# A cross-attention kernel: bias units 2048 columns wide, half of the columns summed in SBUF

## The chip, the cores and the metric

The kernel runs on one core of a Trainium2 chip. Its time is the device time of one execution in microseconds (us). The runs of the kernel before took 2287.95, 2289.59 and 2296.54 us, median 2289.59. The engines are TensorE (PE; PEld is its weight load), VectorE (DVE), ScalarE (ACT), GpSimd (POOL) and SyncE (SP), which here only issues DMAs.

## The reference

Four layers of cross-attention with four batch items, then one layer of self-attention and one of experts. The cross-attention does nearly all of the work. Per layer and item, with F = 128 query rows, T = 2048 context columns, 16 heads and K = 32 hidden units of a bias network on `dist`, a 128 x 2048 array:

```
hbias = jax.nn.relu(dist[..., None] @ Wth + bth)
qs_bias = (hbias @ Wto + bto)[..., 0]
logits = jnp.einsum('btnh,bfnh->bnft', k, q)
logits = logits + bias + qs_bias[:, None]
w = jax.nn.softmax(logits, axis=-1)
out = jnp.einsum('bnft,btnh->bfnh', w, v)
```

So one bias row block (128 x 2048) is needed per layer and item, shared by the 16 heads: 32 units `relu(dist * Wth[k] + bth[k])`, each weighted by `Wto[k]`, and their sum plus the mask.

## The kernel before, in words

After a prologue of some 150 us, the cross-attention runs as 16 steps, one for each layer and item, of 16 heads (slots j = 0 to 15) each. The five engines have programs of their own, which meet at semaphores; the order on each is that in which the code is written. The work of head j in a step:

- PE computes the scores (`scores`) into `ps_s`, four banks of PSUM, in two halves of 1024 columns.
- DVE adds the bias row block (`bias[:, par]`, SBUF) to each half and takes the row extremum on the way (the `tensor_tensor_reduce` of `body`, L615), writes `probs[:, j % 2]`, and from the two extrema makes `negmax` (L618). The first of them waits for `lower_part`, that is until POOL is done with the head before the last, whose buffer it overwrites.
- ACT takes the exponential of `probs` in place (L499).
- POOL splits the result in two 16-bit parts (`parts_of`): a CAST to the upper part (L265), then a subtraction for the lower part (L269), both over 2048 columns. It waits for the exponential. Other POOL work stands between heads: `add_pair` (L283), `base` (L288, L290), `root` (L275), the mask row (L314) and, once a layer, the diagonal matrices (L306).
- SP issues the transposing DMAs of both parts; three heads later PE mixes them with the context (`mix`).

Beside this, each step but the last makes the bias row block of the next step. It has 64 bias units per step, of 1024 columns each: unit m belongs to hidden unit k = m % 32, first the 32 units of columns 0 to 1023, then the 32 of columns 1024 to 2047. ACT makes a unit (`unit_of`, L469) in one of four buffers; one of two engines adds it to the running sum `ps_g` (two PSUM banks, 1024 columns). For six of the 32 hidden units (`BY_TENSOR`, in both halves, so 12 units a step) that is PE, with two float32 matmuls by a diagonal matrix (L386); for the other 52 it is DVE with one instruction, unit times weight plus `ps_g` (L568). The first unit of a half takes the mask row (SBUF) in place of `ps_g`; the last one writes to `bias[:, 1 - par]`. One semaphore, `bias_added`, counts all the adds in order, and each add waits for the one before it. In a slot ACT makes two units before its exponential and two after it; DVE adds two after `negmax`, does the small work of the slot (`x_t`, `f_t`, moments, normalising), adds two more, and then does other small work (`x_all`, `add_head` L584, `q_t` L664).

The prologue makes the first bias row block in another way: units of 2048 columns on ACT (L922), summed by DVE in SBUF (L954).

Of the kernel before, what the change touches and what calls it, by code (L numbers as in the profile page):

```python
# [109 lines left out]
def cross_attention(nc, a, top, mem, sem, sbuf, psum, g_):  # L110
# [13 lines left out]
    unit = sbuf(mem, "unit", [128, 4, T // 2])  # L124
# [43 lines left out]
    diag_ready, opened = sem("diag_ready"), sem("opened")  # L168
# [23 lines left out]
    def at(s, per, off):  # L192

        return s * per + off

# [16 lines left out]
    def _(sp):  # L212
# [8 lines left out]
        def body(kind, s, par):  # L221
# [16 lines left out]
            for j in range(NH):  # L238
                turn(kind, s, j, 0)
                if j == 8 and s + 2 < STEPS:  # L240

                    sp.wait_ge(bias_added, at(s, UNITS, K + 1))
# [16 lines left out]
    def _(pool):  # L259
# [32 lines left out]
        def body(kind, s, par):  # L292
            for j in range(NH):
# [7 lines left out]
                if j == 0 and kind != LAST and (kind == FIRST or (s + 1) % B == 0):  # L301

                    if kind != FIRST:
                        pool.wait_ge(bias_added, at(s, UNITS, 0))
# [20 lines left out]
    def _(pe):  # L325
# [52 lines left out]
        def add_unit(kind, s, m):  # L378

            half, k = m // K, m % K  # L380
            if half == 0 and k == BY_TENSOR[0]:
                pe.wait_ge(diag_ready, (s + 1) // B + 1)
            pe.wait_ge(unit_ready, at(s, UNITS, m + 1))
            pe.wait_ge(bias_added, at(s, UNITS, m))
            for lo in (0, 512):
                mm = pe.matmul(ps_g[:, lo:lo + 512], diag[:, BY_TENSOR.index(k), :], unit[:, m % 4, lo:lo + 512],  # L386
                               start=False, stop=True, skip_group_check=True)
            mm.then_inc(bias_added, 1)
# [53 lines left out]
        def body(kind, s, par):  # L442
            for j in slots(kind):
                if j < NH:
                    scores(kind, s, j)
                    if kind != LAST and 4 * j in BY_TENSOR:
                        add_unit(kind, s, 4 * j)
# [13 lines left out]
    def _(act):  # L461
        def unit_of(kind, s, par, m):

            if kind != FIRST or m >= 4:
                act.wait_ge(bias_added, at(s, UNITS, m - 3))
            half, k = (m // K) % 2, m % K
            lo = (par if m >= UNITS else 1 - par) * T + half * (T // 2)
            to = s + 2 if m >= UNITS else s + 1
            act.activation(unit[:, m % 4, :], side[:, lo:lo + T // 2], ACT.Relu,  # L469
# [16 lines left out]
        def body(kind, s, par):  # L486
            if kind == FIRST:
                for m in range(2):
                    unit_of(kind, s, par, m)
            for j in slots(kind):  # L490
                more = kind != LAST

                if more:
                    for m in (4 * j + 2, 4 * j + 3):
                        unit_of(kind, s, par, m)
# [18 lines left out]
                if more and (j < NH - 1 or s + 2 < STEPS):  # L514
                    if j == NH - 1:
                        act.wait_ge(side_next, at(s, 16, 16))
                    for m in (4 * j + 4, 4 * j + 5):
                        unit_of(kind, s, par, m)
# [10 lines left out]
    def _(dve):  # L529
# [25 lines left out]
        def add_unit(kind, s, par, m):  # L555

            half, k = m // K, m % K
# [878 lines left out]
```

## Time and profile before

| | before |
|---|---|
| median of three runs | 2289.59 us |
| the profiled execution, own time | 2292.3 us |
| its span, first to last instruction | 2290.3 us |
| busy share of the span: PE, DVE, ACT, POOL | 90%, 85%, 83%, 76% |
| prologue and first step's lead | until about 148 us |
| the 15 steps that make bias units | about 148 to 1993 us |
| last step, self-attention, experts | the rest |

The profile is of one execution, about 2.7 us longer than the median of the runs. Engine shares over the whole span mix the steps with the prologue and the end, where other things wait; so a stretch of steps is read by itself, from 600 to 1200 us. The lists of instruction groups give busy time, count and mean; one head in order of time shows what follows what.

### The profile page before, as it was taken

To read this page: it belongs to the slowest core of one execution; us is meant where nothing else is said; L and a number is where in the kernel's file an instruction comes from. 1 tells how busy PE (TensorE), PEld (TensorE's weight loads), DVE (VectorE), ACT (ScalarE), POOL (GpSimd) and SP (SyncE) were. 2 spreads that over 40 slices of the span, in tenths; PEclk is the share of its full clock that TensorE was granted. 3 is DMA by queue.
4 is the path that set the end of the run, shared out by engine and by line. 5 is a ranking of instruction groups with operands and counts; after the bars stand their busy time and mean duration, and the time that the engine had idled before them with its cause. 6 is when DMAs were issued, how large, how long until landed. Compare 5 with 4: busy or idle time off the path is not lost. (4 is left out here: it accounts for less than half of the span.)

```text
span 2290.3 us, 34951 instructions
## 1 busy us (share of the span) xinstructions
PE 2064.8 (90%) x12577; PEld 1372.9 (60%) x12577; DVE 1948.9 (85%) x3211; ACT 1905.2 (83%) x2201; POOL 1730.6 (76%) x733
## 2 busy tenths in 40 slices
PE   3769999999999999999999999999999999987689
PEld 3745656665656566565656565656565565655576
DVE  6989998999999999999999999999999999842541
ACT  5879989999989999999999899999999999732253
POOL 3438978888888888898888888888888888887200
PEclk8679999999999999999999999999999999998779
DMA  6748888888888988888888988888888878787300
GB/s 217 251 114 177 169 168 143 169 157 189 160 174 172 169 169 161 170 175 175 157 178 154 184 154 169 157 174 176 176 171 165 175 134 156 143 144 136 83 1 5
DMA packets 1100895, 359.05 MB, mean 157 GB/s; under 512 B 1075310, under 2 KB 1087284, under 8 KB 1092404
## 3 DMA queue, kind: packets, MB, share of 16 engines
q1 hardware_dynamic: 1096316, 356.61, 77.1%
q8 instruction: 101, 1.65, 0.3%
q10 hardware_dynamic: 4408, 0.22, 0.1%
q14 instruction: 70, 0.57, 0.1%
HBM read 75.47 MB, written 12.85 MB: 39 GB/s over the span
## 5 line engine op out<-in xcount | busy, mean ns | idle before, releaser
L469 ACT ACTIVATE unit<-side,gw_all 128x1024 f32<-128x1024 f32 x960 | 1135.0, 1234 | 4.2 <-PEq L683 3.0
L269 POOL TENSOR_TENSOR part<-probs,part 128x2048 f16<-128x2048 f32 x256 | 1047.1, 4090 | 20.5
L568 DVE SCALAR_TENSOR_TENSOR ps_g<-unit,gw_all,ps_g 128x1024 f32<-128x1024 f32 x720 | 925.7, 1286 | 63.0 <-PE ps_g L386 16.7
L372 PE MATMUL ps_u<-probs_t,ctx_h 128*128 128x256 f16 x6144 | 763.1, 275 | 34.3 <-DMA probs_t<-part 34.2
L372 PEld LDWEIGHTS ps_u<-probs_t,ctx_h 128*128 128x128 f16 x6144 | 604.1, 99 | 232.9 <-issue 147.3
L347 PE MATMUL ps_s<-ctx_t,q_t 128*128 128x512 f16 x3072 | 705.5, 379 | 0.0
L499 ACT ACTIVATE probs<-probs,negmax 128x2048 f32<-128x2048 f32 x256 | 512.5, 2002 | 206.3 <-DVE negmax L618 206.3
L265 POOL CAST part<-probs 128x2048 f16<-128x2048 f32 x256 | 484.2, 1891 | 259.0 <-ACT probs L499 258.9
L615 DVE CUSTOM_DVE_ANT_0 probs<-ps_s,bias 128x1024 f32<-128x1024 f32 x512 | 609.6, 1221 | 15.3 <-PE ps_s L347 9.5
L347 PEld LDWEIGHTS ps_s<-ctx_t,q_t 128*128 128x128 f16 x3072 | 300.9, 98 | 311.2 <-issue 3.7
L386 PE MATMUL ps_g<-unit,diag 128*128 128x512 f32 x720 | 356.4, 618 | 97.9 <-DVE ps_g L568 50.6
L386 PEld LDWEIGHTS ps_g<-unit,diag 128*128 128x128 f32 x720 | 129.9, 192 | 242.1 <-issue 126.0
L613 DVE MEMSET pace<- 128x1 f32 x512 | 30.2, 59 | 86.1 <-PE ps_s L347 68.4
L954 DVE SCALAR_TENSOR_TENSOR bias_sum<-first_unit,gw_all,bias_sum 128x2048 f32<-128x2048 f32 x30 | 89.2, 2973 | 4.2 <-ACT first_unit L922 3.3
L283 POOL TENSOR_TENSOR y_acc<-y_acc,y_part 128x256 f32<-128x256 f32 x80 | 83.2, 1040 | 0.0
L397 PE MATMUL ps_m<-w_value,mix_t 128*128 128x128 f32 x512 | 80.1, 280 | 0.6 <-ACT mix_t L524 0.6
L922 ACT ACTIVATE first_unit<-side,gw_all 128x2048 f32<-128x2048 f32 x32 | 67.0, 2099 | 14.4 <-DVE bias_sum L954 14.4
L397 PEld LDWEIGHTS ps_m<-w_value,mix_t 128*128 128x128 f32 x512 | 69.4, 197 | 2.6 <-issue 0.8
L1079 POOL TENSOR_TENSOR rdev<-dev,half 128x4 f32<-128x4 f32 x3 | 3.1, 1019 | 83.0 <-DVE dev L1360 77.9
L408 PE MATMUL ps_m<-x_t,w_score 128*128 128x128 f32 x488 | 64.4, 275 | 0.0
L618 DVE TENSOR_SCALAR negmax<-tops 128x1 f32<-128x1 f32 x256 | 54.8, 214 | 9.2
L524 ACT ACTIVATE mix_t<-ps_u 128x256 f32<-128x256 f32 x128 | 47.4, 370 | 16.3 <-PE ps_u L372 16.3
(196 smaller groups left out, 1329.7 us busy)
## 6 DMA issues: line engine op xcount, KB each, us to landing
side<-in_fside_BxSxS SPq DMA_DIRECT2D x16, 1024.0 KB, 7.1
mask<-in_mask_Bx1x1xS_ff SPq DMA_DIRECT2D x16, 1024.0 KB, 6.2
ctx_h<-ctx_parts SPq DMA_DIRECT2D x15, 1024.0 KB, 6.3
probs_t<-part SPq DMA_TRANSPOSE x512, 4.3
ctx_parts<-ctx_h SPq DMA_DIRECT2D x4, 1024.0 KB, 6.7
score_weights<-w_score SPq DMA_DIRECT2D x4, 1024.0 KB, 4.5
value_weights<-w_value SPq DMA_DIRECT2D x4, 1024.0 KB, 4.8
w<-in_L_ffn_w SPq DMA_DIRECT2D x16, 256.0 KB
```

What stands on the lines that cost most here:

```text
L265: pool.tensor_copy(part[:, j % 2, 0, :], probs[:, j % 2, :]).then_inc(upper_part, 1)
L269: pool.tensor_tensor(part[:, j % 2, 1, :], probs[:, j % 2, :], part[:, j % 2, 0, :], ALU.subtract).then_inc(lower_part, 1)
L283: pool.tensor_tensor(y_acc[:, :, :], y_acc[:, :, :], y_part[:, p % 2, :, :], ALU.add).then_inc(y_added, 1)
L347: mm = pe.matmul(ps_s[:, lo:lo + 512], q_t[:, q_part, j, :], ctx_t[:, c_part, bcol + lo:bcol + lo + 512], start=(q_part, c_part) == (0, 0) ...
L372: mm = pe.matmul(ps_u[:, 0:256], ctx_h[:, own, c_part, k, :], probs_t[:, par, p_part, k, :, :].rearrange("p h f -> p (h f)"), start=k == 0 ...
L386: mm = pe.matmul(ps_g[:, lo:lo + 512], diag[:, BY_TENSOR.index(k), :], unit[:, m % 4, lo:lo + 512], start=False, stop=True, skip_group_che ...
L397: mm = pe.matmul(ps_m[:, i * 128:(i + 1) * 128], mix_t[:, i * 128:(i + 1) * 128], w_value[:, (head + i) % NH, :], start=True, stop=True)
L469: act.activation(unit[:, m % 4, :], side[:, lo:lo + T // 2], ACT.Relu, scale=gw(to, k), bias=gw(to, K + k)).then_inc(unit_ready, 1)
L499: act.activation(probs[:, j % 2, :], probs[:, j % 2, :], ACT.Exp, scale=-1.0, bias=negmax[:, j % 2:j % 2 + 1], accum_out=sums[:, j:j + 1]) ...
L568: dve.scalar_tensor_tensor(out=bias[:, 1 - par, lo:hi] if k == K - 1 else ps_g[:, :], in0=unit[:, m % 4, :], scalar=gw(s + 1, 2 * K + k), ...
L615: dve.tensor_tensor_reduce(probs[:, j % 2, lo:hi], ps_s[:, lo:hi], bias[:, par, lo:hi], -1.0 / Q_UP, HIGH, ALU.add, ALU.min, tops[:, h:h + ...
L954: dve.scalar_tensor_tensor(out=bias[:, 0, :] if k == K - 1 else bias_sum[:, :], in0=first_unit[:, k % 2, :], scalar=gw_all[:, 2 * K + k:2 ...
```

## The change

A bias unit is now 2048 columns wide, and there are 32 per step. ACT makes one with one instruction, in one of two buffers of 2048 columns (the same space as four of 1024). Its first half of columns (h = 0) is added into `ps_g` in PSUM as before, by PE for twelve of the hidden units and by DVE for the other twenty. Its second half (h = 1) is always added by DVE, in SBUF: unit times weight plus `bias[:, 1 - par]`, the upper half of the next step's bias row block, in place. DVE alternates between the two sums. `bias_added` counts DVE's adds alone, and a new semaphore, `tensor_added`, those of PE. There are twelve diagonal matrices per layer where there were six; PE's adds per step stay at twelve, DVE's at 52.

```diff
-UNITS = 2 * K
-BY_TENSOR = tuple(4 * j for j in range(NH) if j % 4)
-NDIAG = len(BY_TENSOR) // 2
+UNITS = K
+BY_TENSOR = tuple(2 * j for j in range(NH) if j % 4)
+NDIAG = len(BY_TENSOR)
...
-    unit = sbuf(mem, "unit", [128, 4, T // 2])
+    unit = sbuf(mem, "unit", [128, 2, T])
...
+    def added(s, m, h):
+        n = sum(1 for k in range(m) for _ in range(2)) + h + 1 - sum(1 for k in BY_TENSOR if k <= m)
+        return s * (2 * UNITS - NDIAG) + n
...
             pe.wait_ge(unit_ready, at(s, UNITS, m + 1))
-            pe.wait_ge(bias_added, at(s, UNITS, m))
+            pe.wait_ge(bias_added, added(s, m - 1, 0))
...
-            if kind != FIRST or m >= 4:
-                act.wait_ge(bias_added, at(s, UNITS, m - 3))
-            half, k = (m // K) % 2, m % K
-            lo = (par if m >= UNITS else 1 - par) * T + half * (T // 2)
+            if m >= 2:
+                act.wait_ge(bias_added, added(s, m - 2, 1))
+                if m - 2 in BY_TENSOR:
+                    act.wait_ge(tensor_added, at(s, NDIAG, BY_TENSOR.index(m - 2) + 1))
+            elif kind != FIRST:
+                act.wait_ge(bias_added, added(s - 1, UNITS - 2 + m, 1))
+            k = m % UNITS
+            lo = (par if m >= UNITS else 1 - par) * T
-            act.activation(unit[:, m % 4, :], side[:, lo:lo + T // 2], ACT.Relu,
+            act.activation(unit[:, m % 2, :], side[:, lo:lo + T], ACT.Relu,
...
-                    for m in (4 * j + 2, 4 * j + 3):
-                        unit_of(kind, s, par, m)
+                    unit_of(kind, s, par, 2 * j + 1)
...
-                    for m in (4 * j + 4, 4 * j + 5):
-                        unit_of(kind, s, par, m)
+                    unit_of(kind, s, par, 2 * j + 2)
...
-        def add_unit(kind, s, par, m):
-            half, k = m // K, m % K
-            if k in BY_TENSOR:
+        def add_half(kind, s, par, m, h):
+            if h == 0 and m in BY_TENSOR:
                 return
-            lo, hi = half * (T // 2), (half + 1) * (T // 2)
+            lo, hi = h * (T // 2), (h + 1) * (T // 2)
             dve.wait_ge(unit_ready, at(s, UNITS, m + 1))
-            if kind != FIRST or m:
-                dve.wait_ge(bias_added, at(s, UNITS, m))
+            if m:
+                dve.wait_ge(bias_added, added(s, m - 1, h))
+                if h == 0 and m - 1 in BY_TENSOR:
+                    dve.wait_ge(tensor_added, at(s, NDIAG, BY_TENSOR.index(m - 1) + 1))
...
-            dve.scalar_tensor_tensor(out=bias[:, 1 - par, lo:hi] if k == K - 1 else ps_g[:, :], in0=unit[:, m % 4, :],
-                                     scalar=gw(s + 1, 2 * K + k), in1=mask[:, lo:hi] if k == 0 else ps_g[:, :],
+            own = bias[:, 1 - par, lo:hi]
+            into = own if h else ps_g[:, :]
+            dve.scalar_tensor_tensor(out=own if m == K - 1 else into, in0=unit[:, m % 2, lo:hi],
+                                     scalar=gw(s + 1, 2 * K + m), in1=mask[:, lo:hi] if m == 0 else into,
                                      op0=ALU.mult, op1=ALU.add).then_inc(bias_added, 1)
...
-                    add_unit(kind, s, par, 4 * j)
-                    add_unit(kind, s, par, 4 * j + 1)
+                    add_half(kind, s, par, 2 * j, 0)
+                    add_half(kind, s, par, 2 * j, 1)
...
-                    add_unit(kind, s, par, 4 * j + 2)
-                    add_unit(kind, s, par, 4 * j + 3)
+                    add_half(kind, s, par, 2 * j + 1, 0)
+                    add_half(kind, s, par, 2 * j + 1, 1)
```

The order on DVE in one head in which PE has an add, before (a row is line, operation, output and inputs by name, shape, and x for repeats; "ISA" is the add of the bias with the row extremum, and its second row reads the extremum out):

```order
L613 MEMSET pace 128x1
L615 ISA probs,tops<-ps_s,bias 128x1024
L615 ISA tops 128x1
L613 MEMSET pace 128x1
L615 ISA probs,tops<-ps_s,bias 128x1024
L615 ISA tops 128x1
L618 TENSOR_SCALAR negmax<-tops 128x1
L568 SCALAR_TENSOR_TENSOR ps_g<-unit,gw_all,ps_g 128x1024 x3
```

And in the changed kernel, such a head on DVE:

```order
L622 MEMSET pace 128x1
L624 ISA probs,tops<-ps_s,bias 128x1024
L624 ISA tops 128x1
L622 MEMSET pace 128x1
L624 ISA probs,tops<-ps_s,bias 128x1024
L624 ISA tops 128x1
L627 TENSOR_SCALAR negmax<-tops 128x1
L577 SCALAR_TENSOR_TENSOR bias<-unit,gw_all,bias 128x1024
L577 SCALAR_TENSOR_TENSOR ps_g<-unit,gw_all,ps_g 128x1024
L577 SCALAR_TENSOR_TENSOR bias<-unit,gw_all,bias 128x1024
```

There are three adds here as before, but the first and the third now take both tensors, the unit and the sum, from SBUF and write to SBUF.

On ACT, from one exponential to the next in an even head, before:

```order
L499 ACTIVATE probs,sums<-probs,negmax 128x2048
L469 ACTIVATE unit<-side,gw_all 128x1024 x2
L524 ACTIVATE mix_t<-ps_u 128x256
L469 ACTIVATE unit<-side,gw_all 128x1024 x2
L499 ACTIVATE probs,sums<-probs,negmax 128x2048
```

And in the changed kernel:

```order
L506 ACTIVATE probs,sums<-probs,negmax 128x2048
L478 ACTIVATE unit<-side,gw_all 128x2048
L530 ACTIVATE mix_t<-ps_u 128x256
L478 ACTIVATE unit<-side,gw_all 128x2048
L506 ACTIVATE probs,sums<-probs,negmax 128x2048
```

Each pair of units has become one instruction over as many columns, in the same place.

## Rows read from the trace of the kernel before

**Rows 1.** Stretch 600 to 1200 us: busy PE, PEld, DVE, ACT, POOL; clock, DMA.

```profile
600.00:1200.00 600.00, 567.12 (x3452) 363.65 (x3451) 559.22 (x930) 555.09 (x604) 514.79 (x212) 0.99 0.85 168
```

**Rows 2.** Groups, 600 to 1200 us: operation, count, busy, mean ns, idle before.

```profile
L469 ACT ACTIVATE unit<-side,gw_all 128x1024 f32<-128x1024 f32 x314 | 371.5, 1234 | 0.1
L269 POOL TENSOR_TENSOR part<-probs,part 128x2048 f16<-128x2048 f32 x79 | 323.2, 4091 | 6.3
L568 DVE SCALAR_TENSOR_TENSOR ps_g<-unit,gw_all,ps_g 128x1024 f32<-128x1024 f32 x234 | 300.9, 1286 | 21.1 <-PE ps_g L386 6.3
...
L265 POOL CAST part<-probs 128x2048 f16<-128x2048 f32 x78 | 147.5, 1891 | 78.2 <-ACT probs L499 78.1
...
L283 POOL TENSOR_TENSOR y_acc<-y_acc,y_part 128x256 f32<-128x256 f32 x24 | 27.4, 1144 | 0.0
...
L664 DVE TENSOR_TENSOR q_t<-ps_m,q_t 128x512 f16<-128x512 f32 x20 | 13.7, 683 | 0.0
...
L314 POOL TENSOR_SCALAR mask<-mask,gw_all 128x2048 f32<-128x2048 f32 x5 | 9.9, 1986 | 0.0
...
L584 DVE SCALAR_TENSOR_TENSOR x_mid<-ps_m,rsum,x_mid 128x128 f32<-128x128 f32 x20 | 7.0, 348 | 0.4
L275 POOL TENSOR_TENSOR sd<-mom,half 128x1 f32<-128x1 f32 x10 | 5.5, 552 | 0.0
...
L288 POOL TENSOR_TENSOR x_mid<-y_acc 128x128 f32<-128x128 f32 x5 | 2.3, 458 | 0.4
...
L306 POOL TENSOR_TENSOR diag<-ident,gw_all 128x128 f32<-128x128 f32 x6 | 2.2, 401 | 0.0
```

**Rows 3.** Waits, 600 to 1200 us: who for whom, us, times, longest.

```profile
ACT probs L499 <- DVE negmax L618: 44.9, 52, 2.0
...
PE ps_g L386 <- ACT unit L469: 19.1, 13, 1.8
```

**Rows 4.** Order of time, 1060 to 1072 us: start, us, engine, instruction.

```profile
1062.81 0.21 DVE L618 TENSOR_SCALAR negmax<-tops 128x1 f32<-128x1 f32 x1
...
1063.06 2.00 ACT L499 ACTIVATE probs<-probs,negmax 128x2048 f32<-128x2048 f32 x1 [0.19 <-DVE negmax L618]
...
1065.29 1.89 POOL L265 CAST part<-probs 128x2048 f16<-128x2048 f32 x1 [1.02 <-ACT probs L499]
...
1067.26 4.09 POOL L269 TENSOR_TENSOR part<-probs,part 128x2048 f16<-128x2048 f32 x1
...
1067.66 0.06 DVE L613 MEMSET pace<- 128x1 f32 x1 [0.32 <-PE ps_s L347]
...
1070.14 0.21 DVE L618 TENSOR_SCALAR negmax<-tops 128x1 f32<-128x1 f32 x1
1070.27 2.17 DVE L568 SCALAR_TENSOR_TENSOR ps_g<-unit,gw_all,mask 128x1024 f32<-128x1024 f32 x1
...
1071.31 1.71 POOL L283 TENSOR_TENSOR y_acc<-y_acc,y_part 128x256 f32<-128x256 f32 x1
```

**Rows 5.** Line 568: count, ns min/median/max, first and last start.

```profile
L568 DVE SCALAR_TENSOR_TENSOR ps_g<-unit,gw_all,mask x30: 1281/2122/2414, 148.4 to 1931.7; 128x1024 f32<-128x1024 f32 x30
L568 DVE SCALAR_TENSOR_TENSOR bias<-unit,gw_all,ps_g x30: 1279/1280/1283, 203.3 to 1988.2; 128x1024 f32<-128x1024 f32 x30
```

**Rows 6.** Order of time in the prologue, 56 to 64 us.

```profile
54.12 6.02 POOL L802 TENSOR_TENSOR ctx_h<-ctx_n,ctx_h 128x2048 f16<-128x2048 f32 x1
...
56.29 6.00 DVE L954 SCALAR_TENSOR_TENSOR bias_sum<-first_unit,gw_all,bias_sum 128x2048 f32<-128x2048 f32 x1
...
60.12 4.01 POOL L792 TENSOR_SCALAR mask<-mask,gw_all 128x2048 f32<-128x2048 f32 x1
```

**Rows 7.** Lines 269, 283 and 922, columns as in rows 5.

```profile
L269 POOL TENSOR_TENSOR part<-probs,part x256: 4063/4090/4112, 156.2 to 2101.1; 128x2048 f16<-128x2048 f32 x128
...
L283 POOL TENSOR_TENSOR y_acc<-y_acc,y_part x80: 717/736/1801, 209.7 to 2105.1; 128x256 f32<-128x256 f32 x80
...
L922 ACT ACTIVATE first_unit<-side,gw_all x32: 2077/2094/2158, 17.9 to 135.3; 128x2048 f32<-128x2048 f32 x32
```

More of the change, by code:

```diff
@@ L240, in body @@
                 if j == 8 and s + 2 < STEPS:
-                    sp.wait_ge(bias_added, at(s, UNITS, K + 1))
+                    sp.wait_ge(bias_added, added(s, 0, 1))
                     b2 = (s + 2) % B
@@ L303, in body @@
                     if kind != FIRST:
-                        pool.wait_ge(bias_added, at(s, UNITS, 0))
+                        pool.wait_ge(tensor_added, at(s, NDIAG, 0))
                     for n in range(NDIAG):
@@ L378, in add_unit @@
         def add_unit(kind, s, m):
-            half, k = m // K, m % K
-            if half == 0 and k == BY_TENSOR[0]:
+            n = BY_TENSOR.index(m)
+            if n == 0:
                 pe.wait_ge(diag_ready, (s + 1) // B + 1)
             pe.wait_ge(unit_ready, at(s, UNITS, m + 1))
-            pe.wait_ge(bias_added, at(s, UNITS, m))
+            pe.wait_ge(bias_added, added(s, m - 1, 0))
             for lo in (0, 512):
-                mm = pe.matmul(ps_g[:, lo:lo + 512], diag[:, BY_TENSOR.index(k), :], unit[:, m % 4, lo:lo + 512],
+                mm = pe.matmul(ps_g[:, lo:lo + 512], diag[:, n, :], unit[:, m % 2, lo:lo + 512],
                                start=False, stop=True, skip_group_check=True)
-            mm.then_inc(bias_added, 1)
+            mm.then_inc(tensor_added, 1)
         def project(kind, s, j):
@@ L445, in body @@
                     scores(kind, s, j)
-                    if kind != LAST and 4 * j in BY_TENSOR:
-                        add_unit(kind, s, 4 * j)
+                    if kind != LAST and 2 * j in BY_TENSOR:
+                        add_unit(kind, s, 2 * j)
                 for i in range(4):
@@ L487, in body @@
             if kind == FIRST:
-                for m in range(2):
-                    unit_of(kind, s, par, m)
+                unit_of(kind, s, par, 0)
             for j in slots(kind):
@@ L553, in moments_of @@
             dve.bn_aggr(mom[:, w, :], st[:, w, :]).then_inc(mom_ready[w], 1)
[L555 to L558 removed]
+        def add_half(kind, s, par, m, h):
+            if h == 0 and m in BY_TENSOR:
                 return
[L560 removed]
+            lo, hi = h * (T // 2), (h + 1) * (T // 2)
             dve.wait_ge(unit_ready, at(s, UNITS, m + 1))
[L562 to L569 removed]
+            if m:
+                dve.wait_ge(bias_added, added(s, m - 1, h))
+                if h == 0 and m - 1 in BY_TENSOR:
+                    dve.wait_ge(tensor_added, at(s, NDIAG, BY_TENSOR.index(m - 1) + 1))
+            else:
+                dve.wait_ge(mask_ready, at(s, 1, 2))
+                if kind == FIRST:
+                    dve.wait_ge(opened, 1)
+            own = bias[:, 1 - par, lo:hi]
+            into = own if h else ps_g[:, :]
+            dve.scalar_tensor_tensor(out=own if m == K - 1 else into, in0=unit[:, m % 2, lo:hi],
+                                     scalar=gw(s + 1, 2 * K + m), in1=mask[:, lo:hi] if m == 0 else into,
                                      op0=ALU.mult, op1=ALU.add).then_inc(bias_added, 1)
@@ L611, in body @@
                         if h == 0 and j == 0 and kind != FIRST:
-                            dve.wait_ge(bias_added, at(s, UNITS, 0))
+                            dve.wait_ge(bias_added, added(s - 1, UNITS - 1, 1))
                         dve.memset(pace[:, h:h + 1], 0.0)
```

6 lines of the change are left out of this document (1 added, 5 removed).

## The prediction

> **What bounds the kernel now.** I read the stretch of steps first, then its groups, its waits, one head in order of time, and last the few instructions that already look like the new ones.
>
> In the stretch from 600 to 1200 us PE is busy 567 of 600 us, DVE 559, ACT 555 and POOL 515, at a granted clock of 0.99 [rows 1]. Four engines are over 85% busy, so no single one has much to give. DVE stands nearest to its limit, as its adds carry 21.1 us of idle ahead of them, of which only 6.3 is a wait for PE [rows 2]: the rest is the small gap ahead of an add that waits for the last one. ACT waits 44.9 us for `negmax` and PE 19.1 us for bias units [rows 3]: both wait for what DVE paces. POOL has 78.2 us of idle ahead of its CAST [rows 2].
>
> The first adds of the 30 half sums start from 148.4 to 1931.7 us [rows 5], which is 29 halves of a step, so a step takes (1931.7 - 148.4) / 14.5 = 123.0 us, 7.69 us a head. There are 15 such steps, and the change touches only those.
>
> **What is removed.** On ACT, 960 units of 1024 columns at 1.23 us [rows 2] become 480 of 2048 at about 2.09 us, the prologue's same instruction [rows 7]: 2 x 1.23 - 2.09 = 0.37 us for each, 11.8 us a step. I cost this at nothing, since ACT waits for DVE already; were ACT the bound, it would be worth up to 15 x 11.8 = 177 us. On DVE the number of adds stays at 52 a step. Alternating between two sums takes away most of the gaps ahead of them, 14.8 us in 600 [rows 2], 3.0 us a step, 45 us in all. I take nothing for that, for the reason that follows. PE's adds stay as many, at the same columns; the wider unit is merely ready later by some 0.9 us, and PE will have slack. The twelve diagonals in place of six are in the POOL term below.
>
> **What is added.** The adds of the second half take unit and sum both from SBUF. In a step there are 32 of them, and the first add of the other half takes the mask, so 33 adds with two SBUF inputs where there were 2 (the mask adds). What such an add costs is seen in the mask adds: alone 1.28 us, like an add with one PSUM input (1.28), but with a median of 2.12 and a maximum of 2.41 [rows 5]. One of them shows why [rows 4]: it starts at 1070.27 while POOL's subtraction runs until 1067.26 + 4.09 = 1071.35, and it ends at 1072.44, that is 1.09 us behind POOL's end. POOL's next instruction starts at 1071.31 and takes 1.71 us where its minimum is 0.72 and its median 0.74 [rows 4, 7]: it got going only at about 1072.28. So they took turns. The subtraction itself was not stretched. The prologue shows the same with longer operands [rows 6]: POOL ends at 60.14, the DVE add that started at 56.29 ends 2.15 us later at 62.29, and POOL's instruction from 60.12 on lasts until 64.13. All 256 subtractions of before stay within 4.06 to 4.11 us [rows 7], so the adds from PSUM do not disturb them.
>
> The Trainium skill says it as a rule (SBUF — State Buffer, section Who interferes with whom): a VectorE instruction with two SBUF inputs and a GpSimd instruction that reads SBUF exclude one another, and the later one stands still until the earlier one is finished. The trace agrees in the turn of 1.09 us above. By that rule the sum is the one below; if the two shared the port by rate it would be the flat price among the rivals.
>
> Since POOL is busy 515 of 600 us [rows 1], nearly always with 2048 columns from SBUF, the new adds will mostly find it taken. Two things follow.
>
> First a floor. In a step POOL does 16 x (1.89 + 4.09) = 95.7 us of CAST and subtraction [rows 2, 4]. Its other work is 5 x 0.74 of `add_pair` [rows 7], 1.99 for the mask, 2 x 0.55 of roots, 2 x 0.46 of `base` (its second instruction has the size of the first) and 12 x 0.40 of diagonals in 4 of 15 steps, 1.3 [rows 2]; together 3.7 + 2.0 + 1.1 + 0.9 + 1.3 = 9.0. The adds hold the port 33 x 1.09 = 36.0 us. The sum is 140.7 us; less about 0.1 us at each of 33 changes of hand, where one start-up lies beside the other's end, 137.4. That is 14.4 us over the step of before, 15 x 14.4 = 216 us.
>
> Then the order in a head, from the end of its last add (call it 0). The subtraction of this head starts and holds the port to about 4.0. DVE does the next `negmax`: from the first pace of rows 4 at 1067.66 to 1070.14 + 0.21 it took 2.69 us. Its first SBUF add then waits for the subtraction, 1.3 us, and ends at 5.1. The exponential and the way to POOL take from 1063.02 (the end of `negmax`) to the start of the CAST at 1065.29, 2.27 us [rows 4], so the CAST can start at 4.96 and does so at 5.1. DVE's PSUM add runs beside it to 6.4, its second SBUF add then waits for the end of the CAST at about 6.9 and ends near 8.0. The closed loop is `negmax` 2.69 + exponential 2.27 + CAST 1.89 + the second add 1.09 = 7.94 us a head, 127.0 us a step. ACT's units lie inside it: one beside the subtraction, one beside the CAST.
>
> On this loop come, per step: what DVE does behind its last add, 4 x 0.68 of `q_t` and 4 x 0.35 of `add_head` [rows 2], 4.1; POOL's 9.0 from above, since it stands between a subtraction and the next CAST; and once the head with the mask, where three adds want the port, so that the third comes only behind the subtraction, 4.0 + 1.09 = 5.0. What DVE does between its adds (normalising, moments) hides in the 0.5 us wait for the CAST or is little more. Sum: 127.0 + 4.1 + 9.0 + 5.0 = 145.1 us a step, 22.1 more than now, 15 x 22.1 = 331 us. POOL's subtraction waits beside the second add and will read about 5.1 us in the profile.
>
> The profiled execution took 2292.3 us, 2.7 more than the median of the runs. So 2292.3 + 331 = 2624 us, and against the median 2621. The floor gives 2292 + 216 = 2508.
>
> **Rivals.**
>
> *Out of step.* If DVE's first SBUF add comes after the CAST has begun, its second one meets the subtraction and waits 4.0 - 1.3 = 2.7 us, and the head takes about 5.0 us longer. For this speaks that the lead of the add over the CAST is near nothing (both at about 5.0), and that the heads differ in their small work. Against it: DVE asks first in a plain head, and a late head is followed by one that is in step again. One head in four would give 145.1 + 4 x 5.0 = 165.1, and 2292 + 15 x 42.1 = 2924 us; one in eight 2774.
>
> *A flat price.* If the turns fall at random and only DVE's time counts, each of the 31 more adds costs the median of the mask add less the usual one, 2.12 - 1.29 = 0.83 us [rows 2, 5]: 31 x 15 x 0.83 = 386 us, 2678. Against it: the mask add always comes at the same place in a head.
>
> *Not slower: the port is free when the adds come.* POOL idles 85 of 600 us [rows 1], and its CAST waits for the exponential; if DVE's adds fell into that idle time, 0.142 x 123.0 = 17.4 us a step, and if POOL's holding were not needed for the whole instruction, the 3.0 us of gaps would come back: 2292 - 45 = 2247 us. The point from which this decides is 33 adds needing no more than those 17.4 us; at 1.09 each they need 36.0, and the mask adds found the port taken in their median.
>
> **How the numbers follow.** The forecast, with its own range from the floor of 2508 to 2700 (a few heads out of step), has 58%. Out of step (one head in eight or more) has 20%, the flat price 17%, the port free 5%. The range of 8 in 10 goes from 2490, a little under the floor, as the overlap at a change of hand is known from few rows, to 2790, just over one head in eight out of step; what is left out is the 5% of the free port, and about half of out of step. Of the 5% I give 3% to faster by over 0.5% and 2% to within 0.5% (about what a measurement can tell from no change); slower has 95%.
>
> **What would show it.** In the profile of the changed kernel: the adds `bias<-unit,gw_all,bias` with a mean of about 2 us and two clusters (near 1.6 and 2.4), where those with `ps_g` stay at 1.29; the subtraction no longer at 4.09 but near 5.1 in most heads; the CAST up by little; units at 2.09 us, 480 of them; steps of about 145 us; PE's busy share in the steps down to about 80%, ACT's to about 75%. If the subtraction stays at 4.09 and the SBUF adds at 1.28, the port is not the cost and the forecast is wrong in its main term. If SBUF adds of over 3 us are common, the heads are out of step.

## The result, and the profile after

The changed kernel takes 2527.32 us (median of four runs, 2527.14 to 2530.6), the kernel before 2291.24 beside it: a ratio of 1.1031, 95% interval 1.1007 to 1.1055. The forecast was 2621 with a range of 2490 to 2790, so the direction and the range held, and the size was forecast at 331 us for a measured 236.

The stretch from 600 to 1200 us of the changed kernel, which answers to [rows 1] (length; busy us of PE, PEld, DVE, ACT, POOL; clock; DMA):

```profile
600.00:1200.00 600.00, 525.26 (x3056) 328.35 (x3055) 590.31 (x831) 467.06 (x399) 539.08 (x193) 0.95 0.76 150
```

DVE is now "busy" 590 of 600 us and POOL 539 (time in which an instruction stands and waits inside the engine counts as busy), while PE and ACT fell to 525 and 467. The groups of the same stretch, which answer to [rows 2], tell that this is not more work:

```profile
L274 POOL TENSOR_TENSOR part<-probs,part 128x2048 f16<-128x2048 f32 x70 | 341.3, 4875 | 5.6
L478 ACT ACTIVATE unit<-side,gw_all 128x2048 f32<-128x2048 f32 x139 | 290.9, 2093 | 77.2 <-DVE bias L577 72.9 <-PE ps_g L391 3.4 <-issue 0.9
L577 DVE SCALAR_TENSOR_TENSOR bias<-unit,gw_all,bias 128x1024 f32<-128x1024 f32 x135 | 282.1, 2090 | 0.0
...
L270 POOL CAST part<-probs 128x2048 f16<-128x2048 f32 x69 | 132.9, 1927 | 54.6 <-ACT probs L506 54.6
...
L577 DVE SCALAR_TENSOR_TENSOR ps_g<-unit,gw_all,ps_g 128x1024 f32<-128x1024 f32 x79 | 101.0, 1278 | 4.2 <-PE ps_g L391 4.2
...
L288 POOL TENSOR_TENSOR y_acc<-y_acc,y_part 128x256 f32<-128x256 f32 x21 | 35.9, 1709 | 0.0
```

The subtraction (L274) takes 4.88 us on the mean where it took 4.09, `add_pair` (L288) 1.71 where it took 1.14. The adds with both tensors in SBUF take 2.09 us, those with `ps_g` 1.28 as ever. The unit of 2048 columns costs 2.09 us, as read from the prologue. The CAST (L270) hardly changed. All adds of the whole trace (count; ns min/median/max; first and last start):

```profile
L577 DVE SCALAR_TENSOR_TENSOR bias<-unit,gw_all,bias x465: 1272/1902/4506, 152.0 to 2222.2; 128x1024 f32<-128x1024 f32 x155
L577 DVE SCALAR_TENSOR_TENSOR ps_g<-unit,gw_all,ps_g x270: 1270/1277/1291, 150.8 to 2212.5; 128x1024 f32<-128x1024 f32 x135
L577 DVE SCALAR_TENSOR_TENSOR ps_g<-unit,gw_all,mask x15: 1281/2283/2302, 148.0 to 2091.3; 128x1024 f32<-128x1024 f32 x15
```

The first adds with the mask, one a step now, start from 148.0 to 2091.3 us, which is 14 steps: 138.8 us a step, where it was 123.0 [rows 5]. 15 x 15.8 = 237 us, so the 15 steps hold the whole loss.

One head in order of time (start, us, engine, instruction):

```profile
1003.78 4.95 POOL L274 TENSOR_TENSOR part<-probs,part 128x2048 f16<-128x2048 f32 x1
...
1007.12 0.21 DVE L627 TENSOR_SCALAR negmax<-tops 128x1 f32<-128x1 f32 x1
...
1007.25 2.56 DVE L577 SCALAR_TENSOR_TENSOR bias<-unit,gw_all,bias 128x1024 f32<-128x1024 f32 x1
...
1009.59 1.96 POOL L270 CAST part<-probs 128x2048 f16<-128x2048 f32 x1 [0.87 <-ACT probs L506]
1009.73 1.28 DVE L577 SCALAR_TENSOR_TENSOR ps_g<-unit,gw_all,ps_g 128x1024 f32<-128x1024 f32 x1
...
1010.92 1.72 DVE L577 SCALAR_TENSOR_TENSOR bias<-unit,gw_all,bias 128x1024 f32<-128x1024 f32 x1
...
1011.63 4.95 POOL L274 TENSOR_TENSOR part<-probs,part 128x2048 f16<-128x2048 f32 x1
```

The subtraction of the head before ends at 1003.78 + 4.95 = 1008.73. DVE's first SBUF add was issued at 1007.25, waits for that end, and is done at 1009.81: 1.08 us behind it. The CAST ends at 1011.55; the second SBUF add, issued at 1010.92, ends at 1012.64, 1.09 us behind the CAST. The next subtraction, issued at 1011.63, takes 4.95 us, 0.86 more than alone. It is the turn of 1.09 us that was read from a mask add [rows 4], twice a head. From 1003.78 to 1016.58 there is no moment without a POOL instruction or an SBUF add.

### The profile page after: what moved, and what is told of

Read it like the earlier page. It is cut to its first block and busy times, and to the rows that moved or that the text cites. A ratio compares the mean times of both kernels' runs of the same rounds, so it can differ in the third digit from the quotient of the medians.

```text
span 2525.3 us, 34660 instructions
## 1 busy us (share of the span) xinstructions
PE 2147.8 (85%) x12577; PEld 1398.0 (55%) x12577; DVE 2280.3 (90%) x3211; ACT 1819.2 (72%) x1721; POOL 2028.4 (80%) x757
## 5 line engine op out<-in xcount | busy, mean ns | idle before, releaser
L274 POOL TENSOR_TENSOR part<-probs,part 128x2048 f16<-128x2048 f32 x256 | 1233.9, 4820 | 20.5
L478 ACT ACTIVATE unit<-side,gw_all 128x2048 f32<-128x2048 f32 x480 | 1004.4, 2093 | 275.9 <-DVE bias L577 257.0
L577 DVE SCALAR_TENSOR_TENSOR bias<-unit,gw_all,bias 128x1024 f32<-128x1024 f32 x465 | 982.5, 2113 | 0.2 <-issue 0.2
L377 PE MATMUL ps_u<-probs_t,ctx_h 128*128 128x256 f16 x6144 | 782.2, 280 | 29.5 <-DMA probs_t<-part 29.3
L377 PEld LDWEIGHTS ps_u<-probs_t,ctx_h 128*128 128x128 f16 x6144 | 616.8, 101 | 254.5 <-issue 161.0
L270 POOL CAST part<-probs 128x2048 f16<-128x2048 f32 x256 | 494.7, 1932 | 198.1 <-ACT probs L506 198.1
L391 PE MATMUL ps_g<-unit,diag 128*128 128x512 f32 x720 | 412.6, 702 | 248.4 <-ACT unit L478 215.8
L391 PEld LDWEIGHTS ps_g<-unit,diag 128*128 128x128 f32 x720 | 141.9, 212 | 419.7 <-ACT unit L478 229.0
L577 DVE SCALAR_TENSOR_TENSOR ps_g<-unit,gw_all,ps_g 128x1024 f32<-128x1024 f32 x270 | 345.1, 1278 | 13.6 <-PE ps_g L391 13.6
L288 POOL TENSOR_TENSOR y_acc<-y_acc,y_part 128x256 f32<-128x256 f32 x80 | 130.8, 1635 | 0.0
L280 POOL TENSOR_TENSOR sd<-mom,half 128x1 f32<-128x1 f32 x31 | 30.4, 981 | 56.0 <-DVE mom L559 56.0
```

What stands on the lines that cost most here:

```text
L270: pool.tensor_copy(part[:, j % 2, 0, :], probs[:, j % 2, :]).then_inc(upper_part, 1)
L274: pool.tensor_tensor(part[:, j % 2, 1, :], probs[:, j % 2, :], part[:, j % 2, 0, :], ALU.subtract).then_inc(lower_part, 1)
L288: pool.tensor_tensor(y_acc[:, :, :], y_acc[:, :, :], y_part[:, p % 2, :, :], ALU.add).then_inc(y_added, 1)
L377: mm = pe.matmul(ps_u[:, 0:256], ctx_h[:, own, c_part, k, :], probs_t[:, par, p_part, k, :, :].rearrange("p h f -> p (h f)"), start=k == 0 ...
L391: mm = pe.matmul(ps_g[:, lo:lo + 512], diag[:, n, :], unit[:, m % 2, lo:lo + 512], start=False, stop=True, skip_group_check=True)
L478: act.activation(unit[:, m % 2, :], side[:, lo:lo + T], ACT.Relu, scale=gw(to, k), bias=gw(to, K + k)).then_inc(unit_ready, 1)
```

## The experiments

Ten kernels ran, called e1 to e10 below. Ratios are to the kernel before, run beside each on the same chip. A head's time is the distance from its `negmax` to the next one, and where heads are compared by number it is the mean of 13 steps.

**Free the port, keep all else (e1).** In the changed kernel the second-half adds take their second tensor from PSUM:

```diff
+            other = into
+            if h and m and FREED(m):
+                other = ps_g[:, :]
+                dve.wait_ge(bias_added, added(s, m, 0))
+                if m in BY_TENSOR:
+                    dve.wait_ge(tensor_added, at(s, NDIAG, BY_TENSOR.index(m) + 1))
...
-                                     scalar=gw(s + 1, 2 * K + m), in1=mask[:, lo:hi] if m == 0 else into,
+                                     scalar=gw(s + 1, 2 * K + m), in1=mask[:, lo:hi] if m == 0 else other,
```

FREED is true of all units here. Expected:

> The changed kernel, but every VectorE add of the second half (except the first, with the mask) takes ps_g in PSUM as its second tensor in place of the bias row in SBUF: as many instructions, columns, units and buffers, one SBUF input each. (The second half's sum is thus left out.) TensorE's add waits for the second-half add of the unit before. Theory 1, the shared port: VectorE's adds with two SBUF inputs and GpSimd's reads take turns, and the step is their sum. Then the adds read 1.28 us, the subtraction 4.09, the step falls from 138.8 to 118-123 us, the time to 2240-2300 us. Theory 2, the coarser hand-over: two buffers of 2048 columns and the alternation make ScalarE, TensorE and VectorE wait for one another. Then the time stays at 2450 us or more. Theory 3, a flat price on VectorE alone: the same time as theory 1, but with the subtraction still near 4.9 us.

Measured: 2291.12 us, ratio to the kernel before 0.9985 (0.9967 to 1.0003). The loss is gone, and nothing is won. In its groups from 600 to 1200 us:

```profile
L479 ACT ACTIVATE unit<-side,gw_all 128x2048 f32<-128x2048 f32 x157 | 327.5, 2090 | 14.2 <-DVE bias L584 13.6
L275 POOL TENSOR_TENSOR part<-probs,part 128x2048 f16<-128x2048 f32 x78 | 319.2, 4093 | 6.2
...
L584 DVE SCALAR_TENSOR_TENSOR bias<-unit,gw_all,ps_g 128x1024 f32<-128x1024 f32 x156 | 199.2, 1280 | 20.9 <-PE ps_g L392 6.0 <-ACT unit L479 1.7 <-DVE ps_g L584 0.5
```

The same adds over the same columns take 1.28 us and the subtraction 4.09. So where the second tensor lies accounts for the whole loss, and the coarser units and buffers cost nothing in sum (theory 2 falls). The subtraction is back at 4.09, so its stretch came from those adds too (theory 3, a price on DVE alone, falls). ACT has 37 us less work here than before (518 of 600 us against the 555 of [rows 1]), and it bought no time, since ACT waits for DVE.

**Free one of the two adds in a head (e2, e3).** The same edit with FREED true of even units (the first SBUF add, e2) or of odd ones (the second, e3).

> As e1_one_input, but only the second-half adds of the even units (the first of the two in a head, which waits for the subtraction) take ps_g in place of the SBUF sum; 17 adds with two SBUF inputs per step are left. Theory 1 as a sum of port time: 137.4 less 16 x 1.09 is 120 us, under VectorE's own pace, so the step is about 123 us and the time 2290-2330 us. Theory 1 as the closed loop (extremum, exponential, CAST, second add): the second add still waits for the CAST, a plain head stays at 7.84 us, the step at about 132 us or more, the time 2420-2480 us. Theory 2: 2480 us or more.

> As e1_one_input, but only the second-half adds of the odd units (the second of the two in a head, which waits for the CAST) take ps_g; 17 adds with two SBUF inputs per step are left. Sum of port time: as e2_first_freed, 2290-2330 us. Closed loop: the add behind the CAST drops out of the loop, which falls to 6.8 us a head, so VectorE's own pace with a wait of about 1.3 us a head for the subtraction is left, 123-128 us a step, 2290-2370 us. Theory 2: 2480 us or more. So e3 below e2 by over 80 us speaks for the loop, equal times for the sum.

Measured: 2440.69 us (ratio 1.0637, 1.0587 to 1.0687) without the first, 2369.5 (1.0327, 1.0279 to 1.0374) without the second. The first unit takes the mask and stays as it was, so e2 leaves 18 adds a step on the port (not the 17 expected) and e3 leaves 17. A sum of port time would have both at 2290 to 2330, and one add of 1.09 us in 15 steps, 16 us, apart; they differ by 71 us. To free the add that waits for the subtraction brings 87 us, to free the one behind the CAST 158. The closed loop had that order, and e2 within its range; e3 came out at the upper end of its range, and the margin of 80 us that was asked for was missed by a little.

Not all of the 71 us is the loop: beside the extra add, a small instruction of DVE meets the subtraction once a step in e2 (last section), and its head 13 takes 8.81 us where that of the changed kernel takes 7.81. A plain head shows the loop by itself. Head 9 takes 7.79 us in the changed kernel, 7.79 without the first add and 6.85 without the second; in the kernel before it took 6.81.

**Take time from POOL that is not in the loop (e4, e5).** The subtraction becomes a second CAST, in the changed kernel (e4) and in the one before (e5):

```diff
-            pool.tensor_tensor(part[:, j % 2, 1, :], probs[:, j % 2, :], part[:, j % 2, 0, :],
-                               ALU.subtract).then_inc(lower_part, 1)
+            pool.tensor_copy(part[:, j % 2, 1, :], probs[:, j % 2, :]).then_inc(lower_part, 1)
```

> The changed kernel, but GpSimd makes the lower part with a second CAST of probs in place of the subtraction (1.89 us and one SBUF input in place of 4.09 and two; the lower part is thus left out). Port time falls by 16 x 2.2 = 35 us a step, from 137.4 to 102. Theory 1 as a sum of port time: VectorE's own pace is left, about 123 us a step, 2290-2330 us. Theory 1 as the closed loop: the subtraction is not in it, the second add still waits for the first CAST, a plain head stays near 7.8 us, the step near 132-136 us, 2430-2490 us. Theory 2 (coarser hand-over): 2500 us or more.

> The kernel before with the same second CAST in place of the subtraction, as a control of e4_light_subtraction. All theories: GpSimd does not set the pace of the steps there, and only 2 adds a step meet it, so 2291 us less at most 30 for the waits of the mask adds and less what the last step, which runs at GpSimd's pace, gives back (16 x 2 us at most): 2230-2291 us.

Measured: 2393.9 us (ratio 1.0439, 1.0386 to 1.0492) for the changed kernel, 2266.35 (0.9883, 0.9832 to 0.9933) for the one before. The control, e5, is where every theory put it. The changed kernel is 133 us faster but still 103 over the kernel before, with port time of only some 102 us a step by the expectation. Its `negmax` in four heads of a row, and then those of the changed kernel:

```profile
975.13 0.21 DVE L626 TENSOR_SCALAR negmax<-tops 128x1 f32<-128x1 f32 x1
...
982.92 0.21 DVE L626 TENSOR_SCALAR negmax<-tops 128x1 f32<-128x1 f32 x1
...
990.71 0.21 DVE L626 TENSOR_SCALAR negmax<-tops 128x1 f32<-128x1 f32 x1
...
998.49 0.21 DVE L626 TENSOR_SCALAR negmax<-tops 128x1 f32<-128x1 f32 x1
```

```profile
1024.72 0.21 DVE L627 TENSOR_SCALAR negmax<-tops 128x1 f32<-128x1 f32 x1
...
1032.52 0.21 DVE L627 TENSOR_SCALAR negmax<-tops 128x1 f32<-128x1 f32 x1
...
1040.39 0.21 DVE L627 TENSOR_SCALAR negmax<-tops 128x1 f32<-128x1 f32 x1
...
1048.26 0.21 DVE L627 TENSOR_SCALAR negmax<-tops 128x1 f32<-128x1 f32 x1
```

The distances are 7.79, 7.79 and 7.78 us with the short second CAST, and 7.80, 7.87 and 7.87 with the subtraction. These are heads 5, 6 and 7. A plain head hardly sees the subtraction, 0.01 to 0.09 us of the 2.2 us by which it was shortened: with the port relieved, the loop of extremum, exponential, CAST and second add sets it. What e4 won in the steps lies in the other heads, where POOL's small work and the mask stand in line behind the subtraction: head 0 takes 8.59 us where it took 10.54, head 12 takes 8.49 for 11.67. So it came in under the 2430 to 2490 of the loop, which had left those heads as they were.

**The same adds without wider units (e6).** In the kernel before, the adds of units 32 to 63 sum in the bias row:

```diff
+            own = bias[:, 1 - par, lo:hi]
+            into = own if half else ps_g[:, :]
-            dve.scalar_tensor_tensor(out=bias[:, 1 - par, lo:hi] if k == K - 1 else ps_g[:, :], in0=unit[:, m % 4, :],
-                                     scalar=gw(s + 1, 2 * K + k), in1=mask[:, lo:hi] if k == 0 else ps_g[:, :],
+            dve.scalar_tensor_tensor(out=own if k == K - 1 else into, in0=unit[:, m % 4, :],
+                                     scalar=gw(s + 1, 2 * K + k), in1=mask[:, lo:hi] if k == 0 else into,
```

> The kernel before, but VectorE's adds of units 32 to 63 (the second half of the columns, in heads 8 to 15) sum in the SBUF bias row instead of ps_g: units stay 1024 columns wide, the order and the count stay. (TensorE's six adds of that half still go to ps_g and so are left out of the result.) 28 adds with two SBUF inputs per step, all in the second eight heads. Theory 1: heads 0 to 7 stay at 7.7 us, heads 8 to 15 need 8 x (5.98 + 0.56 + 3.4 x 1.09), about 10.2 us each, so the step grows by about 20 us, the time to 2500-2650 us. Theory 2: nothing is wider or coarser, so 2291 us within 15.

Measured: 2830.98 us, ratio 1.2338 (1.2279 to 1.2396), far over what theory 1 gave. 27 such adds a step (the expectation had counted one too many) cost 538 us here, while 33 cost 236 in the changed kernel. The order of time in a slow head, POOL and DVE, and all these adds of the trace:

```profile
1052.52 14.01 DVE L570 SCALAR_TENSOR_TENSOR bias<-unit,gw_all,bias 128x1024 f32<-128x1024 f32 x4
1055.91 1.70 POOL L283 TENSOR_TENSOR y_acc<-y_acc,y_part 128x256 f32<-128x256 f32 x1
...
1057.57 2.88 POOL L265 CAST part<-probs 128x2048 f16<-128x2048 f32 x1
...
1060.53 4.92 POOL L269 TENSOR_TENSOR part<-probs,part 128x2048 f16<-128x2048 f32 x1
...
1072.03 1.89 POOL L265 CAST part<-probs 128x2048 f16<-128x2048 f32 x1 [6.58 <-ACT probs L499]
1072.12 1.88 DVE L545 TENSOR_SCALAR x_n<-x_all,mom,rs 128x128 f32<-128x128 f32 x1
```

```profile
L570 DVE SCALAR_TENSOR_TENSOR bias<-unit,gw_all,bias x375: 1264/2723/4920, 210.5 to 2528.0; 128x1024 f32<-128x1024 f32 x188
```

Four adds in a row take 14.01 us from 1052.52, and end at 1066.53. POOL's `add_pair`, CAST and subtraction go in between, each before the next add: the last add meets the subtraction of 1060.53, which had come first. This is the "out of step" of the prediction. Here nothing that uses PSUM lies between two SBUF adds, and each of the four waits for a POOL instruction of its own; half of all adds of the trace take over 2.7 us. A price per add does not exist, then: it hangs on which POOL instruction the add meets.

**Give POOL's CAST to ACT in every other head (e7).** ACT has time in the changed kernel (467 of 600 us).

```diff
+CAST_SLOTS = (1, 3, 5, 7, 9, 11, 13, 15)
...
-            pool.tensor_copy(part[:, j % 2, 0, :], probs[:, j % 2, :]).then_inc(upper_part, 1)
+            if not by_scalar(kind, j):
+                pool.tensor_copy(part[:, j % 2, 0, :], probs[:, j % 2, :]).then_inc(upper_part, 1)
...
+                    if by_scalar(kind, j):
+                        act.wait_ge(exp_ready, at(s, NH, j + 1))
+                        if kind != FIRST or j >= 2:
+                            act.wait_ge(upper_turned[j % 2], at(s, 8 * NH, 16 * (j // 2)))
+                        act.wait_ge(upper_part, at(s, NH, j))
+                        act.activation(part[:, j % 2, 0, :], probs[:, j % 2, :], ACT.Copy).then_inc(upper_part, 1)
```

> The changed kernel, complete, but in the eight odd heads of each step but the last ScalarE makes the upper 16-bit part (a Copy of 2048 columns behind the exponential, about 2.0 us) in place of GpSimd's CAST. Port time falls by 8 x 1.89 = 15 us a step to about 122, ScalarE's work grows from 108 to 124 us. Theory 1: the step falls to 124-132 us, the time to 2320-2430 us, short of the kernel before. Theory 2: ScalarE, which waits for the adds, becomes later still: 2527 us or more.

Measured: 2510.4 us, ratio 1.0942 (1.0899 to 1.0986): 17 us of the 236. Theory 1 as I had put it, by port time, failed here. Two heads in order of time show what took its place:

```profile
1040.85 2.00 ACT L511 ACTIVATE probs<-probs,negmax 128x2048 f32<-128x2048 f32 x1 [0.61 <-DVE negmax L638]
...
1042.98 1.91 ACT L518 ACTIVATE part<-probs 128x2048 f16<-128x2048 f32 x1
...
1044.80 2.08 ACT L483 ACTIVATE unit<-side,gw_all 128x2048 f32<-128x2048 f32 x1
...
1047.28 2.09 ACT L483 ACTIVATE unit<-side,gw_all 128x2048 f32<-128x2048 f32 x1
...
1047.98 0.21 DVE L638 TENSOR_SCALAR negmax<-tops 128x1 f32<-128x1 f32 x1
...
1049.27 1.99 ACT L511 ACTIVATE probs<-probs,negmax 128x2048 f32<-128x2048 f32 x1
```

In the head with the CAST on ACT, the exponential at 1040.85 still waits 0.61 us for its `negmax`, and the CAST and two units follow. The next head's `negmax` ends at 1048.19, and its exponential starts only at 1049.27. ACT is late by 1.1 us, and so is POOL's next CAST. Over a step the eight heads with the CAST on ACT take 4.1 us less than in the changed kernel, and the eight others 3.3 us more. So ACT, whose units stand ahead of the exponential in the rows above, took most of what POOL gave back.

**Another order of the adds (e9, e10).** In the changed kernel, a head's four adds as given by ORDER (here that of e9), with the counts of `bias_added` to match:

```diff
+ORDER = lambda j: ((2 * j, 0), (2 * j, 1), (2 * j + 1, 1), (2 * j + 1, 0))
...
-                    add_half(kind, s, par, 2 * j, 0)
-                    add_half(kind, s, par, 2 * j, 1)
+                    for m, h in ORDER(j)[:3]:
+                        add_half(kind, s, par, m, h)
```

> The changed kernel, complete, with VectorE's four adds of a head in the order: PSUM half of the even unit, SBUF half of the even unit, SBUF half of the odd unit, PSUM half of the odd unit. The port time is as before, 137.4 us a step. As a sum of port time: 2500-2540 us, no change. As a closed loop: the PSUM add no longer lies beside the CAST but behind the second SBUF add, so a head is longer by 1.29 us, 16 x 1.29 x 15 = 310 us, 2780-2850 us.

> As e9_sbuf_together, but in the order: both PSUM halves, then both SBUF halves, with the head's small work ahead of the last. As a closed loop: the PSUM add lies beside the subtraction, the first SBUF add takes the port at its end and the second at the CAST's end, as now: 2510-2560 us. If the first SBUF add comes later than the CAST (PSUM add 1.3 us, normalising and copies on top), it meets the CAST and the second one the subtraction: up to 5 us in such a head, 2600 us and more.

Measured: 2647.97 us (ratio 1.1546, 1.1513 to 1.1578) with the SBUF adds together, 2677.69 (1.1675, 1.1642 to 1.1708) with the PSUM adds first. The adds and POOL's work are the same in both and in the changed kernel, so their sum alone is out as the measure. e9 came out under the loop's 2780: not every head fell back by the whole add. The largest change is in head 13, 13.14 us for 7.81, where a small instruction waits out the subtraction (last section); the others I have not followed. e10 went the second way of its expectation. A head of it, POOL and DVE:

```profile
1075.51 2.67 DVE L584 SCALAR_TENSOR_TENSOR ps_g<-unit,gw_all,ps_g 128x1024 f32<-128x1024 f32 x2
...
1077.86 1.89 POOL L277 CAST part<-probs 128x2048 f16<-128x2048 f32 x1 [1.64 <-ACT probs L513]
1078.10 7.74 DVE L584 SCALAR_TENSOR_TENSOR bias<-unit,gw_all,bias 128x1024 f32<-128x1024 f32 x2
1079.83 4.92 POOL L281 TENSOR_TENSOR part<-probs,part 128x2048 f16<-128x2048 f32 x1
...
1091.34 1.89 POOL L277 CAST part<-probs 128x2048 f16<-128x2048 f32 x1 [6.58 <-ACT probs L513]
```

Two PSUM adds from 1075.51 hold DVE up to 1078.1, the CAST has begun at 1077.86, and the two SBUF adds behind it take 7.74 us, since the second of them finds the subtraction of 1079.83 in front. The next CAST waits until 1091.34.

**A faster kernel: the mask adds off the port (e8).** e5 showed that the kernel before, too, pays for its two mask adds a step: there their median is 1.28 us, where it was 2.12 [rows 5]. ACT can write the first unit of each half straight into `ps_g`, so that the mask is the only SBUF input of the add. ACT makes it one place later, when `ps_g` is free:

```diff
+            if m % K == 0:
+                if m or kind != FIRST:
+                    act.wait_ge(bias_added, at(s, UNITS, m))
+                else:
+                    act.wait_ge(opened, 1)
...
-            act.activation(unit[:, m % 4, :], side[:, lo:lo + T // 2], ACT.Relu,
+            act.activation(ps_g[:, :] if k == 0 else unit[:, m % 4, :], side[:, lo:lo + T // 2], ACT.Relu,
...
-                    for m in (4 * j + 2, 4 * j + 3):
+                    for m in ((4 * j,) if j % 8 == 0 else ()) + (4 * j + 2, 4 * j + 3):
...
-                    for m in (4 * j + 4, 4 * j + 5):
+                    for m in (4 * j + 4, 4 * j + 5)[j % 8 == 7:]:
...
-            dve.scalar_tensor_tensor(out=bias[:, 1 - par, lo:hi] if k == K - 1 else ps_g[:, :], in0=unit[:, m % 4, :],
+            dve.scalar_tensor_tensor(out=bias[:, 1 - par, lo:hi] if k == K - 1 else ps_g[:, :], in0=ps_g[:, :] if k == 0 else unit[:, m % 4, :],
```

> The kernel before, complete, with its two mask adds a step taken off the shared port: ScalarE writes the first unit of each half (units 0 and 32) straight into ps_g, and VectorE's first add takes it from there, so that the mask row is its only SBUF input. ScalarE makes that unit at the start of the next slot, one place later, since ps_g must be free. Theory 1: the mask adds fall from 1.89 us on the mean to 1.28, 2 x 0.6 x 15 = 18 us at most, 2273-2288 us, if ScalarE's unit that waits for ps_g delays no exponential. Theory 2 (ScalarE's order matters more): the exponential of heads 0 and 8 is late by one unit, 1.2 us twice a step, and the time is 2291 or up to 36 us longer.

Measured: 2271.07 us (six runs, 2269.36 to 2273.94), ratio 0.9903 (0.9886 to 0.9921). It beats both kernels, by 1.0% over the one before. The mask adds of its whole trace, and ACT's wait for `ps_g` (us, times):

```profile
L572 DVE SCALAR_TENSOR_TENSOR ps_g<-ps_g,gw_all,mask x30: 1281/1283/1284, 148.0 to 1910.5; 128x1024 f32<-128x1024 f32 x30
```

```profile
  DVE bias L572: 12.2, 25
```

All 30 take 1.28 us, and ACT waits for `ps_g` 12.2 us in all, hidden in its slack. The 23 us won lie a little over the 18 that the adds alone give; the interval (0.8% to 1.1%, 18 to 26 us) takes in both. POOL's `add_pair`, which stood behind them, is back at 0.73 us on the mean in the stretch, from 1.14 [rows 2].

## Why the prediction was right, and where it was off

**What bounds the kernel before: right.** DVE paces the steps. e1 took 7% of ACT's work away and won nothing, so costing ACT's gain at nothing was right. The gaps ahead of the adds did go in the changed kernel: 0.0 us of idle ahead of the SBUF adds and 4.2 ahead of the others, in the groups above, against the 21.1 of [rows 2]. They were worth nothing beside the turns. (In e1 they are back, 20.9 us, as each freed add waits for the `ps_g` just written.)

**The mechanism and its price: right.** Turns of 1.09 us between DVE's adds with two SBUF inputs and POOL's instructions, read from one mask add, are what the trace shows twice a head, and e1 shows that the rest of the change costs no time in sum.

**The closed loop: right in kind, 1% too long.** The sum had 7.94 us for a plain head; the rows above have 7.80 to 7.87. That the loop is there is shown by head 9: neither a freed first add (e2) nor a short second CAST (e4, 7.78 us) shortens it, a freed second add (e3) does, by 0.94 us. The waits that hang on it are there as well (ACT's for `negmax`, PE's for units; ACT's for DVE's second add is new, as the two buffers are handed back one SBUF add at a time):

```profile
ACT unit L478 <- DVE bias L577: 72.9, 100, 2.4
...
PE ps_g L391 <- ACT unit L478: 63.2, 30, 4.7
ACT probs L506 <- DVE negmax L627: 56.5, 70, 2.2
```

**The floor: kept, with the loop right beside it.** The step of 138.8 us lies just over the floor of 137.4, and the port is in fact nearly full: from 600 to 1200 us of the changed kernel's trace a POOL instruction or an add with two SBUF inputs is under way in 588 of 600 us, which is 136.0 us of a step. Heads such as 5 and 9 leave the port free for 0.47 us, while the CAST waits for the exponential; there the loop holds, at 7.79 to 7.81 us. Heads 6 and 7 leave no such gap and take 7.86 to 7.87: their CAST, like the one at 1009.59 above (1.96 us for 1.89 [rows 2]), waits out the first SBUF add too, and there the port holds. So both limits lie within 0.1 us of one another in a plain head. The prediction had them 7.7 us a step apart and did not foresee this; it is a coincidence of this kernel. The experiments tell them apart: in e4 the port is taken in 481 of 600 us, yet its plain heads still take 7.78 us, and in e9 and e10, with the same adds, it stands free for 33 and 47 of 600 us. Neither a full port nor a step near the floor says, then, that less port time would bring the whole loss back.

**What was added to the loop: mis-sized, the term that failed.** The sum had 18.1 us a step for the heads that are not plain (4.1 for DVE's small work, 9.0 for POOL's, 5.0 for the head with the mask). Measured are 138.8 - 16 x 7.85 = 13.2. So of the 6.3 us a step by which 145.1 was too much, 4.9 lie here and the rest in the loop. The mask head shows how:

```profile
980.17 2.29 DVE L577 SCALAR_TENSOR_TENSOR ps_g<-unit,gw_all,mask 128x1024 f32<-128x1024 f32 x1
...
981.32 1.71 POOL L288 TENSOR_TENSOR y_acc<-y_acc,y_part 128x256 f32<-128x256 f32 x1
...
982.37 1.74 DVE L577 SCALAR_TENSOR_TENSOR bias<-unit,gw_all,mask 128x1024 f32<-128x1024 f32 x1
...
984.90 1.89 POOL L270 CAST part<-probs 128x2048 f16<-128x2048 f32 x1
985.23 2.64 DVE L577 SCALAR_TENSOR_TENSOR bias<-unit,gw_all,bias 128x1024 f32<-128x1024 f32 x1
```

Three adds want the port, as expected (2.29, 1.74 and 2.64 us). But the third waits for the CAST and not for the subtraction. POOL's `add_pair` and `base` stand ahead of the CAST and take turns with the adds, so that the CAST itself comes late enough for the third add to be next. The mask's 5.0 and POOL's small work were counted one on top of the other, while they fill the same time: head 0 takes 10.54 us, 2.7 over a plain one, where the sum had 5.0 for the mask and about 1.7 of POOL's 9.0 beside it (one `add_pair`, two of `base`).

**Out of step: there, but rare.** It was given 20% for one head in eight. It happens in one head of sixteen, head 12: POOL prepares the mask row behind head 10, which makes head 11's CAST and subtraction late, and head 12's first SBUF add meets that subtraction near its start:

```profile
1081.73 4.08 POOL L274 TENSOR_TENSOR part<-probs,part 128x2048 f16<-128x2048 f32 x1
...
1083.06 3.83 DVE L577 SCALAR_TENSOR_TENSOR bias<-unit,gw_all,bias 128x1024 f32<-128x1024 f32 x1
```

The add of 1083.06 waits for a subtraction that started at 1081.73 and takes 3.83 us. Fifteen adds of 465 are that long, one a step. That the other heads stay in step hangs on the order of the adds and on what lies between them. In e6 86 of 375 adds take over 4 us. In e10 31 of 465 do, two a step: its heads 4 and 8 take 13.47 and 13.48 us where they took 8.47 and 9.22, close to the 5.0 us more that the prediction gave such a head, and nearly all that e10 loses against the changed kernel. In e9 only one add is as long, so its 121 us have another cause.

**The flat price and the free port: wrong.** 0.83 us for each of 31 more adds gave 2678; the adds grew by 0.8 us (1.29 to 2.09), so the price per add was about right, but 31 x 0.8 = 25 us a step became 15.8. DVE had 41 us of idle in 600 before, 8.4 us a step, and has 10 now, 2.2 a step [rows 1]: some 6 of the 9 us in question went into time that had been idle. That is an account of the sum and not tested by itself. A free port would have been faster than before; the median SBUF add of 1.90 us excludes it.

**The signs named.** The subtraction near 5.1 us (4.95 in the head shown), SBUF adds of about 2 us on the mean and units at 2.09 us came as named. PE's share fell to 88% and not to about 80%, ACT's to 78% for about 75%. The shorter step explains only a part of PE's, and the rest is open.

## What to carry to other kernels

Before a sum is moved from PSUM to SBUF on VectorE, count the adds that then have two SBUF inputs, and look at how much of the time GpSimd works on SBUF: each add takes a turn with it, and both engines lose. What a turn costs is not a constant: it hangs on which GpSimd instruction the add meets, and the order of the adds alone moved the time by 121 and 150 us. In the changed kernel, with an add from PSUM between them, nearly all SBUF adds take 1.3 to 2.6 us. Back to back, half of those of e9 take at most 1.52 us, but others, in e6 and e10, wait out a whole subtraction and take 4.9. Work taken from an engine that waits for another one was worth nothing here, and the place to look for gains is a single instruction that already pays such a turn, as the mask add did.

## What the runs showed that I had not expected

A VectorE instruction with one tensor from SBUF can take a turn too. In the rows of the narrow-unit experiment (e6) above, the normalising of a 128 x 128 tile from SBUF to SBUF (L545) takes 1.88 us at 1072.12 and ends 0.08 us behind the CAST; its median in the kernel before is 0.35 us. It is no single row. The same instruction in e9, all 15 of the trace:

```profile
L558 DVE TENSOR_SCALAR x_n<-x_all,mom,rs x15: 1530/3700/3708, 160.7 to 2183.2; 128x128 f32<-128x128 f32 x15
```

Fourteen of them take 3.70 us and end about 0.1 us behind POOL's subtraction, and in e2 fourteen of 15 take 1.88 us in the same way. In the changed kernel the median stays at 0.35 us, so it is no part of the 236 us, but e2 and e9 pay for it. The Trainium skill (SBUF — State Buffer, section Who interferes with whom) says that `tensor_scalar` can run in a mode that takes both ports and then contends with GpSimd; the waits in these rows agree.
